# The last attention round's group order and step slots, its tables, zeros and first sorted loads placed among its steps

### Which function is being tuned?

```python
# layer 0, attention: 16 heads of 8, softmax over 512 keys; residual added
x = x + softmax(q @ k.T / sqrt(8)) @ v @ w_out
# layer 0, ffn: a second attention with a relative-position term
x1 = layernorm(x)
att = softmax((ac + bd) / sqrt(8))          # bd: rotated position scores
src = x + (att @ v) @ wo
x2 = layernorm(src)
sel = sigmoid(x2 @ sel_w)                   # 32 experts
scores, idx = top_k(sel, 4)
src = src + sum over the 4 chosen e: scores_e * relu(x2 @ keys[e]) @ values[e]
# layer 1: Laplacian attention, then a top-1 mixture of 8 experts and a shared expert
```

### What does the change do?

In the last round alone, the fourth relative group stands one place earlier (its order is relative, relative, plain, relative, relative, plain, plain, plain), and the steps from the output projection to the ranks and rows move with it. The 16 gated copies take half a slot each, rank and rows stand closer, and the 16 scatters take slots 1011 to 1026, each waiting for its own gated copy. The three table parts become steps in slots 1009.5, 1011 and 1012.5. SyncE's tail zeros and both queues' first row loads stand ahead of the barrier. For that `zin` and the tables move to other places in SBUF, `zin` over the normed input of attention, and three small layer-1 tiles trade places.

```diff
@@ constants @@
-KIND = (0, 0, 1, 0, 1, 0, 1, 1)
-HEADS_OF = (0, 1, 0, 2, 1, 3, 2, 3)
+TOKENS = 4096
+ROUNDS = TOKENS // T
+KIND = (0, 0, 1, 0, 1, 0, 1, 1) * (ROUNDS - 1) + (0, 0, 1, 0, 0, 1, 1, 1)
+HEADS_OF = (0, 1, 0, 2, 1, 3, 2, 3) * (ROUNDS - 1) + (0, 1, 0, 2, 3, 1, 2, 3)
-LAST_REL, LAST_PLAIN = 5, 7
+LAST_REL, LAST_PLAIN = (5,) * (ROUNDS - 1) + (4,), 7
@@ attention_steps @@
-        r = b + 16 * LAST_REL
+        r = b + 16 * LAST_REL[it]
...
+        last = it == rounds - 1
         for n in range(TT * TOPK):
-            put(r + 44 + n, "gated", it, n)
-        put(r + 51, "rank", it)
+            put(r + 44 + (n / 2 if last else n), "gated", it, n)
+        put(r + (48.5 if last else 51), "rank", it)
         for n in range(3):
-            put(r + 53 + n, "rows", it, n)
+            put(r + (49, 50, 50.5)[n] if last else r + 53 + n, "rows", it, n)
         for n in range(TT * TOPK):
-            put(r + 62 + 4 * n, "scatter", it, n)
+            put(r + 51 + n if last else r + 62 + 4 * n, "scatter", it, n)
+        if last:
+            for n, slot in enumerate((49.5, 51, 52.5)):
+                put(r + slot, "table", it, n)
@@ SBUF places: the tables and zin leave the place after the weights @@
-             ("down_w", [P, E1 + 1, 2 * P], F32), ("zin", [P, 4, 4, P], F32), ("xinT", [P, 2, T], F32),
+             ("down_w", [P, E1 + 1, 2 * P], F32), ("xinT", [P, 2, T], F32),
...
+            [("tables_place", [P, TABLES_PLACE], F32), ("ends", [E0, 32], F32),
...
+            [("zin_place", [P, TABLES_PLACE + 2 * TT * P], F32), ("zin", [P, 4, 4, P], F32)],
@@ sync (SP) @@
-            sp.wait_ge(ring2_free, RING2["prob", GROUPS * (rounds - 1) + LAST_REL, 15] + 1)
+            sp.wait_ge(ring2_free, RING2["prob", GROUPS * (rounds - 1) + LAST_REL[-1], 15] + 1)
...
-            sp.drain().then_inc(attention_done, 1)
-            sp.wait_ge(attention_done, ENGINES)
-
             def zero_tails(n_e, tail_t, sorted_rows, width, total, count):
...
+            for s in range(4):
+                load_rows(s)
+            sp.drain().then_inc(attention_done, 1)
+            sp.wait_ge(attention_done, ENGINES)
...
-            for s in range(4):
-                load_rows(s)
@@ gpsimd @@
                     if n == 0:
                         pool.wait_ge(rows_ready, g + 1)
-                        pool.wait_ge(gated_ready, TT * TOPK * (g + 1))
+                    pool.wait_ge(gated_ready, TT * TOPK * g + n + 1)
@@ scalar @@
-            act.drain().then_inc(attention_done, 1)
-            act.wait_ge(attention_done, ENGINES)
-
             act.wait_ge(table_dve, 3)
             act.wait_ge(scattered, rounds * TT * TOPK * 16)
             act.wait_ge(zeroed, (2 + E0) * 16)
...
             for s in range(4):
                 load_fourth(s)
+            act.drain().then_inc(attention_done, 1)
+            act.wait_ge(attention_done, ENGINES)
@@ tensor: expert_tables becomes three parts, called as steps @@
+                elif what == "table":
+                    pe.wait_ge(cums_ready, rounds)
+                    if n:
+                        pe.wait_ge(table_dve, n)
+                    misc_turn(step)
+                    expert_tables(E0, TILES0, cums[:, TT, :], width, past, n).then_inc(misc_full, 1)
             pe.drain().then_inc(attention_done, 1)
             pe.wait_ge(attention_done, ENGINES)
-            expert_tables(E0, TILES0, cums[:, TT, :], width, past, 0)
+            pe.wait_ge(table_dve, 3)
@@ vector @@
+                elif what == "table":
+                    misc_filled(step)
+                    expert_tables(E0, TILES0, P, tail_i, count, ends, width, past, expert_i, place_i, n)
+                    dve.wait_ge(table_dve, n + 1)
+                    dve.tensor_copy(spare[:, :], neghalf[:, 0:1]).then_inc(misc_free, 1)
             dve.drain().then_inc(attention_done, 1)
             dve.wait_ge(attention_done, ENGINES)
-            expert_tables(E0, TILES0, P, tail_i, count, ends, width, past, expert_i, place_i, 0)
```

More of the change, by code:

```diff
@@ L34 @@
 (S1, K1), (S2, K2) = [(-float(z.real), float(z.imag) ** 2) for z in np.roots(ERF_A[::-1]) if z.imag > 0]
-KIND = (0, 0, 1, 0, 1, 0, 1, 1)
-HEADS_OF = (0, 1, 0, 2, 1, 3, 2, 3)
+TOKENS = 4096
+ROUNDS = TOKENS // T
+KIND = (0, 0, 1, 0, 1, 0, 1, 1) * (ROUNDS - 1) + (0, 0, 1, 0, 0, 1, 1, 1)
+HEADS_OF = (0, 1, 0, 2, 1, 3, 2, 3) * (ROUNDS - 1) + (0, 1, 0, 2, 3, 1, 2, 3)
 GROUPS = 2 * NG
 NPROB = 12
-LAST_REL, LAST_PLAIN = 5, 7
+LAST_REL, LAST_PLAIN = (5,) * (ROUNDS - 1) + (4,), 7
 PV = (10, 10, 18, 18)
-TOKENS = 4096
 CAP = TOKENS + P
@@ L51 @@
 TILES1 = TOKENS // P + E1
+TABLES_PLACE = (16 + NPROB + 3 * HG + 3 + 8 + 1 + 4 + 1 + 2 + 1) * T + 2 * TT * 32
 LAP_PLACE = 118 * P
@@ L104, in attention_steps @@
         for h in range(HG):
-            if KIND[g % GROUPS] == 0:
+            if KIND[g] == 0:
                 put(16 * g - 25 + 4 * h, "rot", g, h)
@@ L154, in build @@
     order1 = {engine: layer1_steps(engine, rounds) for engine in LAYER1}
-    MISC = order_of(steps, ("zT", "v", "shift", "heads", "onT", "out", "x2T", "sel", "rank"))
+    MISC = order_of(steps, ("zT", "v", "shift", "heads", "onT", "out", "x2T", "sel", "rank", "table"))
     PAIR = order_of(steps, ("proj", "rep", "rot"))
@@ L238, in build @@
          _, pm_f, pos_f, wpart, colrows,
-         keys, vals, gate_up, down_w, zin, xinT, hT, key_t, y_tm, ends, past, width, expert_i,
-         place_i, tail_i, count, moved, chosen, hop,
+         keys, vals, gate_up, down_w, xinT, hT, key_t, y_tm, chosen, hop,
+         _, ends, past, width, expert_i, place_i, tail_i, count, moved, _, zin,
          xn1, z1, xfT, xn1T, qkT, q1T, k1T, ls1, ls2, v1, o1, _, lz, la, lt, lp, sgn, sg, hm, xes, lg, m81, i81,
          mask1, base1, sc1, cvec, zin1, xinT1, sg1, hm1, hmT1, y1_tm, ends1, past1, width1, expert1_i,
-         place1_i, tail1_i, count1, biasl, w_l1, rows1, slots1, choice1, slot1f, tokens1, apart1, yg,
+         place1_i, tail1_i, count1, slots1, choice1, slot1f, tokens1, apart1, yg, biasl, w_l1, rows1,
          _, prep_t, prep_e, onehot, relc, shift, _, yk) = region(
@@ L258, in build @@
             [("keys", [P, E0 * P], F32), ("vals", [P, E0 * P], F32), ("gate_up", [P, E1 + 1, 4 * P], F32),
-             ("down_w", [P, E1 + 1, 2 * P], F32), ("zin", [P, 4, 4, P], F32), ("xinT", [P, 2, T], F32),
+             ("down_w", [P, E1 + 1, 2 * P], F32), ("xinT", [P, 2, T], F32),
              ("hT", [P, 2, T], F32), ("key_t", [P, 2, 4, P], F32), ("y_tm", [P, 3, 4, P], F32),
-             ("ends", [E0, 32], F32),
+             ("chosen", [P, TT * TOPK, E0], F32), ("hop", [P, TT * TOPK], F32)],
+            [("tables_place", [P, TABLES_PLACE], F32), ("ends", [E0, 32], F32),
              ("past", [E0, TILES0], F32), ("width", [E0, 32], F32), ("expert_i", [1, TILES0], I32),
-             ("place_i", [1, TILES0], I32), ("tail_i", [1, E0], I32), ("count", [E0, 32], F32), ("moved", [P, E0], F32), ("chosen", [P, TT * TOPK, E0], F32), ("hop", [P, TT * TOPK], F32)],
+             ("place_i", [1, TILES0], I32), ("tail_i", [1, E0], I32), ("count", [E0, 32], F32), ("moved", [P, E0], F32)],
+            [("zin_place", [P, TABLES_PLACE + 2 * TT * P], F32), ("zin", [P, 4, 4, P], F32)],
             [("xn1", [P, 2, TT, P], F32), ("z1", [P, TT, P], F32), ("xfT", [P, T], F32), ("xn1T", [P, T], F32),
@@ L277, in build @@
              ("tail1_i", [1, E1], I32),
-             ("count1", [E1, 32], F32), ("biasl", [P, T], F32), ("w_l1", [P, 2, P], F32), ("rows1", [P, 1, P], F32),
+             ("count1", [E1, 32], F32),
              ("slots1", [P, TT], I32), ("choice1", [P, TT], F32), ("slot1f", [P, TT], F32), ("tokens1", [P, TILES1], I32), ("apart1", [P, 4], F32),
-             ("yg", [P, 2, TOPK, TT, P], F32)],
+             ("yg", [P, 2, TOPK, TT, P], F32), ("biasl", [P, T], F32), ("w_l1", [P, 2, P], F32), ("rows1", [P, 1, P], F32)],
             [("bias_place", [P, LAP_PLACE], F32), ("prep_t", [P, T + P], F32), ("prep_e", [P, T + P], F32),
@@ L419, in rel @@
         def rel(g):
-            return KIND[g % GROUPS] == 0
+            return KIND[g] == 0
         def rel_count(g):
-            return g // GROUPS * NG + HEADS_OF[g % GROUPS]
+            return g // GROUPS * NG + HEADS_OF[g]
         def u_of(g):
-            return HEADS_OF[g % GROUPS] % 2
+            return HEADS_OF[g] % 2
         LAP = [0, 4 * P, 7 * P, 9 * P, 10 * P]
@@ L916, in _, with expert_tables @@
             ins.then_inc(pe_prep, 1)
+            def expert_tables(n_e, n_t, cum, width_t, past_t, n):
+                if n == 0:
+                    pe.matmul(misc[0:32, 128:128 + n_e], ones[:, 0:32], cum, start=True, stop=True)
+                    return pe.matmul(misc[0:n_e, 0:32], cum, ones[:, 0:32], start=True, stop=True)
+                if n == 1:
+                    pe.matmul(misc[0:n_e, 64:96], tri[0:n_e, 0:n_e], width_t[0:n_e, 0:1].to_broadcast([n_e, 32]),
+                              start=True, stop=True)
```

(48 more changed lines are left out.)

### What does the profiler show before the change?

One profiled execution on the slowest core, in us unless ns is written; L12 is line 12 of the kernel. 1 busy time (PEld: TensorE's weight loads), 2 busy tenths in 40 slices (PEclk: granted clock), 3 DMA queues, 4 the chain that ended last, 5 costly groups with the idle time before them and its releaser, 6 DMA issues.

```text
span 2206.2 us, 29129 instructions
## 1 busy us (share of the span) xinstructions
PE 1891.4 (86%) x9518; PEld 1246.3 (56%) x9518; DVE 1354.4 (61%) x2824; ACT 1126.5 (51%) x1956; POOL 937.0 (42%) x1115
## 2 busy tenths in 40 slices
PE   5999899999989998999999899989993594777674
PEld 3665566566656655765666566657651583444353
DVE  5566856675676567566756665675652244888643
ACT  1455555555555555555555555555552242888711
POOL 3332545244433534452444335343523245777224
PEclk9999999999999999999999999999997796888887
DMA  1000000000000000000000000000021673111023
GB/s 46 1 1 5 1 8 13 6 3 10 8 5 5 11 10 1 7 11 8 1 13 8 6 3 11 7 1 7 11 79 38 187 205 111 48 48 49 20 77 108
DMA packets 89711, 66.11 MB, mean 30 GB/s; under 512 B 11405, under 2 KB 81818, under 8 KB 89562
## 3 DMA queue, kind: packets, MB, share of 16 engines
q1 hardware_dynamic: 71866, 39.11, 6.3%
q0 software_dynamic: 10496, 21.58, 3.1%
q10 hardware_dynamic: 7200, 3.54, 0.6%
HBM read 35.67 MB, written 28.53 MB: 29 GB/s over the span
## 4 chain that ended last, share of the span: by engine, by line
PE 61%; DVE 15%; POOL 8%; issue 6%; SPq 4%; ACT 3%; DMA 2%; POOLq 1%; ACTq 0%; DVEq 0%
PE ring L989 10%; PE acc L1029 10%; PE ring L1012 8%; PE ring L1016 5%; PE ring L1017 5%; PE ring L1018 5%; DVE negmax L1440 4%; POOL yg L682 4%; PE ring L992 3%; DVE rot_a L1431 2%; DVE rot_b L1432 2%; PE misc L927 2%; SPq L512 2%; PE misc L934 1%; PE misc L999 1%
## 5 line engine op out<-in xcount | busy, mean ns | idle before, releaser
L1440 DVE TENSOR_REDUCE negmax<-ring 128x1 f32<-128x512 f32 x1024 | 694.0, 688 | 443.4 <-PE ring L989 253.3
L743 ACT ACTIVATE probs<-ring 128x512 f32<-128x512 f32 x1024 | 604.2, 597 | 606.0 <-PE ring L1018 406.4
L989 PE MATMUL ring<-kmask,qrep 96*128 96x512 f32 x1024 | 455.6, 445 | 73.1 <-DVE negmax L1440 71.3
L1012 PE MATMUL ring<-qrep,kmask 128*128 128x512 f32 x1024 | 414.8, 406 | 9.7 <-ACT probs L743 9.3
L989 PEld LDWEIGHTS ring<-kmask,qrep 96*128 96x128 f32 x1024 | 193.6, 189 | 284.1 <-DVE negmax L1440 152.6
L631 POOL TENSOR_TENSOR rot_a<-rot_a,rot_b 128x512 f32<-128x512 f32 x128 | 163.5, 1277 | 214.3 <-DVE rot_b L1432 213.9
L1029 PE MATMUL acc<-probs,vext 128*9 128x512 f32 x2048 | 249.4, 605 | 0.1
L585 POOL TENSOR_TENSOR pool_spare<-neghalf 128x1 f32<-128x1 f32 x64 | 12.4, 193 | 516.3 <-ACT krep L736 514.1
L1012 PEld LDWEIGHTS ring<-qrep,kmask 128*128 128x128 f32 x1024 | 194.5, 190 | 65.3 <-ACT qrep L752 14.6
L636 POOL TENSOR_TENSOR u_lo<-rot_a,u_hi 128x512 fp32r<-128x512 f32 x128 | 165.6, 1294 | 97.9 <-ACT u_hi L748 97.9
L992 PE MATMUL ring<-pos_hi,u_hi 128*128 128x512 f32 x512 | 204.1, 399 | 0.0
(11 more groups left out here) (306 smaller groups left out, 2760.5 us busy)
## 6 DMA issues: line engine op xcount, KB each, us to landing
ys<-y_tm SPq DMA_DIRECT2D x40, 256.0 KB, 2.6
zin<-xs SPq DMA_DIRECT2D x120, 64.0 KB, 2.1
zin<-xs SPq DMA_DIRECT2D x40, 66.0 KB, 1.9
zin<-xs ACTq DMA_DIRECT2D x40, 64.0 KB, 2.3
xs<-zeros SPq DMA_DIRECT2D x33, 64.0 KB, 1.5
x_in<-in_x SPq DMA_DIRECT2D x8, 256.0 KB, 2.6
xs<-xk,slots POOLq DMA_INDIRECT x128, 2.3
yg<-ys,slots POOLq DMA_INDIRECT x128, 2.5
```

What stands on the lines that cost most here:

```text
L743: act.activation(probs[:, i % NPROB, :], ring2[:, i % 2, :], ACT.Exp, scale=float(HD) ** -0.5).then_inc(ring2_free, 1)
L989: ins = pe.matmul(ring1[:, r % 2, :], qrep[0:96, g % 3, t * P:(t + 1) * P], kmask[0:96, HG * (g % 3) + h, :], start=True, stop=not rel(g))
L1012: ins = pe.matmul(ring2[:, r % 2, :], kmask[:, HG * (g % 3) + h, at_keys], qrep[:, g % 3, :], start=True, stop=not rel(g))
L1440: dve.tensor_reduce(negmax[:, g % 2, t, h:h + 1], ring1[:, r % 2, :], AX.X, ALU.max, negate=True).then_inc(ring1_free, 1)
```

### How fast was the old version?

| what | before |
|---|---|
| median of 3 runs | 2208.94 us (2205.41 to 2211.06) |
| the profiled execution's own time | 2208.01 us |
| its span in the trace | 2206.2 us |
| PE busy | 1891.4 us (86%) |
| DVE busy | 1354.4 us (61%) |
| ACT busy | 1126.5 us (51%) |
| POOL busy | 937.0 us (42%) |

### Did it help?

New time over old: 0.984, so faster.

| | before | after |
|---|---|---|
| median | 2210.0 us (4 runs, 2205.41 to 2214.11) | 2174.27 us (4 runs, 2171.33 to 2178.49) |
| ratio to before | | 0.984, 95% interval 0.9814 to 0.9867 |
| profiled execution, its own time | 2208.01 us | 2178.49 us |
| its span | 2206.2 us | 2176.7 us |
| PE busy | 1891.4 us | 1895.7 us |

A forecast was written before the change was run, and what follows sets the result against it. TensorE bounds the kernel up to the end of attention, then a serial chain; ending row issues at 1689 instead of 1727.2 us saves 38 us, with clock gain and 0 to 3 us order cost beside it: 2171 us, range 2162 to 2183.

The forecast's parts named there:

- one chain of scatters, tables, zeros and row loads: Between attention and the expert stage: a serial gap, each piece waiting for the one before; overlapping them saves 38 us.
- the 19 us of zeros: SyncE's tail zeros behind attention: issued from about 1655 us, they end near 1676 us, hidden beside the scatters.
- a slot of 0.99 us: End of attention: from scores of slots 991 to 1023; rows step at slot 1010.5, slots ready near 1657 us.
- The cost of the group order: Last round of attention: the new order moves work but removes none, at a cost of 0 to 3 us.
- The reading that the queue, not TensorE, hands on the saving: Row loads before layer 1: its weights and later loads hang on this queue; issues end at 1689, not 1727.2 us.
- The microsecond or two from the clock: TensorE behind attention: some 15 us of gap remain, so the clock may come back a microsecond or two sooner.
- TensorE over 97% busy in most slices: Up to the end of attention: the core is bound by TensorE, over 97% busy in most slices.

### Why was the prediction right, and which of its terms missed?

The prediction was 2171 us with a range of 2162 to 2183 us, a saving of 38 us; measured are 2174.27 us and 35.7 us (the interval of the ratio allows 29 to 41 us).

**The main cause: the zeros, and with them the tables, left the serial chain.** The prediction read the pause behind attention as one chain of scatters, tables, zeros and row loads, and hid the 19 us of zeros beside the scatters. That is what happened. From the start of the last scatter to the first row load it took 25.4 us before and 3.0 us after, which is 22.4 of the 34.1 us by which the row loads came earlier. With only the zeros put back behind the scatters this stretch was 24.0 us again, and the kernel took 2193.98 us, 19.7 us more than the changed one. In that kernel the tables still ran beside the scatters, so of the 22.4 us some 21 are the zeros and 1.5 the tables. The prediction let the zeros run from 1655 to 1676 us, which with its own 19 us would be 1674 us; they ran from 1659.2 to 1679.1 us, and ended 4 us before the last scatter began, so the slip cost nothing.

**The second cause: the scatters start 11.8 us earlier, by the order and the dense steps together.** The dense steps are the gated copies half a slot apart (a slot is one place in the list of steps that the engines walk), ranks, rows and scatters closer behind them, and each scatter waiting for its own copy alone. It takes both. With the new order alone the first scatter came 1.7 us earlier (1671.5 against 1673.2 us), since it waited 7.3 us for the gated copies, and the kernel took 2208.43 us against 2211.11 us before. With the dense steps alone, the groups in the old order, it came 1.0 us earlier (1672.2 us), and the kernel took 2184.66 us, 10.4 us more than the changed one. Together they bring 11.8 us. The executions did not begin their last round at the same moment (1425.7 us before, 1426.0 us changed, 1426.8 us with the order alone, 1427.5 us with the dense steps alone); counted from there it is 2.9 us for either alone and 12.1 us for both, so the reading stands. The order puts the last relative group earlier, and the dense steps keep the gated copies from holding up the scatters: with them the first scatter followed the slots by 0.5 us, with the order alone by 7.3 us. Which of the dense steps does how much was not run apart; the last gated copy of the changed kernel ended at 1662.6 us and the first scatter started at 1661.4 us, so by these two figures a wait for all copies would have held the first scatter by about 1.2 us (an estimate). The two causes add up: 22.4 us and 11.8 us, less 0.1 us by which the 16 scatters spread out longer, make the 34.1 us.

**The term that was mis-sized: a slot of 0.99 us.** The prediction took 0.99 us a slot from the last 32 slots of before and had the slots ready near 1657 us. They were ready at 1661.0 us, and the row loads were issued from 1686.4 to 1693.0 us, not from 1682 to 1689 us. In the changed kernel the last relative scores end in slot 975, at 1619.6 us, where the expert keys are issued. The 34.5 slots from there to the rows step, with its lag, took 41.4 us up to the cast that makes the slots ready, where 0.99 us a slot and 3 us of lag would make 37.2 us: the 4 us that were missed. Less the lag it is 1.11 us a slot.

What differs is the mix of steps. Of the 32 slots measured before, 20 hold scores alone and 12 also make the maxima of later groups, for VectorE to reduce; of these 34.5, 28 make maxima. With the dense steps in the old group order the same 34.5 slots, with the same norm and top-4 steps, hold 12 slots with maxima (and 2.5 behind the last scores), and they took 35.2 us, from 1636.5 to 1671.7 us. So the order, by the mix that it puts into these slots, makes them slower; no run took the maxima alone out of them. Where the keys are issued in the changed kernel, and then in the one with the old order:

```profile
1619.60 0.87 SPq L491 DMA_DIRECT2D keys<-in_keys  x1
...
1636.53 0.87 SPq L491 DMA_DIRECT2D keys<-in_keys  x1
```

Stretches of the changed kernel, and behind them one of the kernel before (window, length, busy us of PE, PEld, DVE, ACT, POOL, granted clock, DMA):

```profile
1630.00:1640.00 10.00, 8.32 (x40) 4.70 (x32) 7.88 (x22) 4.55 (x8) 1.04 (x1) 0.85 0.63 173
...
1650.00:1660.00 10.00, 7.15 (x50) 3.07 (x42) 7.97 (x35) 8.27 (x22) 0.00 (x0) 1.00 0.00 0
1660.00:1670.00 10.00, 8.78 (x46) 4.11 (x38) 3.22 (x13) 5.99 (x13) 4.48 (x5) 0.83 0.45 132
...
1650.00:1660.00 10.00, 7.76 (x43) 3.79 (x42) 2.08 (x11) 7.42 (x16) 3.60 (x3) 1.00 0.11 32
```

From 1620 to 1660 us VectorE is busy for 29.6 of 40 us in the changed kernel; from 1630 to 1670 us of the kernel before it is 22.6. TensorE is below full in both (34.8 and 33.9 of 40 us), so the missing TensorE time is not what sets them apart. Nor is the granted clock, though it fell below 1 twice in the changed kernel: with the loads put back behind the barrier, and with the zeros put back behind the scatters, it was 1.00 in every such stretch from 1600 to 1660 us, and the same 34.5 slots took 40.7 and 40.9 us.

**The cost of the group order, put at 0 to 3 us, was 4.5 to 6 us, and off the path.** Attention's last step came 6.3 us later. With the order alone it was 5.6 us later (1678.67 against 1673.11 us), but with the dense steps in the old order it was 8.2 us later (1681.30 us); counted from the start of the last round these are 6.0, 4.5 and 6.4 us. So either one delays it and the delays do not add; which wait sets them was not isolated. In the changed kernel the last step still ended 6 us ahead of the first row load, so the delay by itself costs nothing.

**The reading that the queue, not TensorE, hands on the saving was right.** The barrier now opens behind the twelfth load, so TensorE won 30.6 us and the row loads 34.1 us, and the first gather of layer 1 came 32.9 us earlier, near the shift of the queue. With the loads put back behind the barrier TensorE started 3.5 instead of 6.9 us after the first load, and the kernel took 2176.41 us, no faster. What starts on TensorE before layer 1's weights are issued is stopped by them either way: the first transposes behind the weights came at 1710.05 us there and 1711.36 us in the changed kernel. No run shows a gain from loading ahead of the barrier, for which `zin` was moved.

**The microsecond or two from the clock did not come.** From the first row load to the first gather of layer 1 it took 121.5 us before and 122.7 us after, and 121.4 and 121.5 us with the zeros put back behind the scatters and with the old group order; so what was hoped for is not seen, and a difference of a microsecond varies by execution. The clock still falls in the shorter pause, as these stretches of the changed kernel show:

```profile
1680.00:1690.00 10.00, 0.00 (x0) 0.00 (x0) 0.13 (x1) 0.00 (x0) 3.45 (x4) 0.50 0.29 83
...
1680.00:1700.00 20.00, 6.74 (x36) 6.34 (x37) 2.80 (x5) 1.20 (x2) 6.97 (x19) 0.54 0.41 124
1700.00:1720.00 20.00, 11.03 (x82) 10.84 (x81) 4.63 (x8) 4.54 (x8) 4.14 (x16) 0.74 0.82 235
1720.00:1740.00 20.00, 20.00 (x183) 20.00 (x182) 10.55 (x18) 10.78 (x19) 9.82 (x37) 1.00 0.80 220
```

The granted clock is 0.54 right behind the pause, close to the lower level of 1.2 GHz, and 1.00, the level of 2.4 GHz, in the first full stretch. The Trainium skill ("TensorE: Matmul & The Clock Gate", What's actually happening) says that the throttled level is the default and that activity releases it; by that rule, a shorter pause that is still empty falls to the lower level all the same, and the trace agrees, with 0.50 from 1680 to 1690 us.

**Why the profiled pair shows less than the medians.** From the first gather of layer 1 to the end it took 364.2 us before and 367.6 us in the changed kernel's profiled execution. The other four kernels, which leave that part alone too, needed 364.1, 364.6, 364.2 and 367.0 us. So some 3 us there vary by execution and belong to no part of the change: the 32.9 us by which the first gather came earlier, less 3.4 us, are the 29.5 us of the profiled pair. The remaining 3 us up to the difference of the medians lie between executions.

**A reading that nothing rested on.** The prediction called TensorE over 97% busy in most slices of attention. In the 20 us stretches from 1520 to 1640 us it is 94 to 100%, but over 1655 us from the start it is 93%, and only about a quarter of the page's slices reach 97%.

### What carries over to other kernels?

When a pause lies between two stages, list its pieces in order and ask of each what it really waits for: here tables and zeros needed only the counts, not the scatters, and moving them beside the scatters paid 22.4 us though the work itself became no shorter. Moving a piece forward pays only as far as all that it waits for comes forward too: the order alone brought 1.7 us, the dense steps alone 1.0 us, both 11.8 us (2.9, 2.9 and 12.1 us counted from the start of the last round). And size the slots of a stretch by slots with the same mix of steps: 0.99 us a slot where 12 of 32 make maxima, 1.11 us where 28 of 34.5 do.

### What did the runs show of the hardware?

- In all six traces the second of these 16 scatters starts 4.2 to 4.3 us after the first (the last column of the timeline has 3.1 to 3.2 us of it as "issue"), and every later one 1.26 to 1.28 us after the one ahead. In the round before, the second followed by 1.41 us. The wait of the second for its gated copy had long been met, and in the kernels with the old form only the first scatter waits at all; the cause was not looked for. It is about 3 us on the path in both kernels. The first two scatters of the last two rounds, kernel before:

```profile
1512.19 1.11 POOL L654 DMA_INDIRECT xs<-xk,slots  x1 [8.97 <-ACT xk L775]
1513.60 0.96 POOL L654 DMA_INDIRECT xs<-xk,slots  x1 [0.30 <-issue]
...
1673.22 1.10 POOL L654 DMA_INDIRECT xs<-xk,slots  x1 [17.95 <-ACT xk L775]
1677.41 0.96 POOL L654 DMA_INDIRECT xs<-xk,slots  x1 [3.09 <-issue]
```

- The last scatter ends on GpSimd at 1683.40 + 0.96 = 1684.36 us and the loads that wait for it start at 1686.41 us, 2.05 us later; 2.04 us with the old group order. The Trainium skill ("DMA: Bandwidth & Descriptors", Anatomy of one DMA — SWDGE (gpsimd) path) puts the fixed cost of a DMA at about 2.0 us, most of it the receipt of the last write; the trace agrees with the length and does not show how it divides.
- The 32 zero writes of 64 KB took 19.1 us to issue with the queues empty and 19.9 us beside the scatters. The overlap cost less than 1 us.
